# A third value buffer for the recurrent scans, and cross attention moved in among them

## The edit

There are three replicated buffers instead of two: the third lies where quantized activations are kept (for chunk 0 elsewhere). The scan function is split into states (the four scans) and outputs (the product with `r`). The states of unit 0 stand ahead of the last scaling of the feed-forward, its outputs ahead of the rounding, and the states of unit 1 between the two gates. `f_decayed` (an Exp of ScalarE, which the scans read) moves into the last Hadamard transform, and GpSimd's product of unit 0 moves to the end of the turn before. In the scanning turn, the first row tile's attention weights are transposed ahead of the selector matmuls of unit 6, half of its products with the values stand between those of units 6 and 7, and half after. The attention values are now loaded from ScalarE's queue, each half after two groups of exponentials.

```diff
-        vrep = mix
...
+        def vrep(n, u):
+            if u % 3:
+                return mix[u % 3 - 1]
+            at = SL if isinstance(n, int) and n == 0 else XQ
+            return area(at, 1024).rearrange("p (c t) -> p c t", c=4)
...
-            def repeat_values(n, units):
+            def repeat_values(n, units, after=None):
                 for u in units:
                     m, vg = u // 4, u % 4
                     if u == 0:
+                        if after is not None:
+                            sp.wait_ge(*after)
+                        sp.wait_ge(*read_out("front", n, "v", 1))
+                    elif u == 1:
                         sp.wait_ge(*filled("front", n, "r"))
-                    if u == 1:
+                    elif u == 2:
                         sp.wait_ge(*filled("front", n, "g", 1))
-                    if u >= 2:
-                        sp.wait_ge(s["scanned"], 7 * n + u - 1)
+                    else:
+                        sp.wait_ge(s["scanned"], 7 * n + u - 2)
...
                     ship(6)
+                    sp.wait_ge(s["scanned"], 7)
                     load_matrix(0, range(1, 3))
                     ship(7)
-                if cross_now:
-                    for half in range(2):
-                        load_v(k, back[0], half)
...
-                    repeat_values(number(ahead), range(0, 4))
+                    repeat_values(number(ahead), range(0, 4), (s["asum_done"], 24) if quantize_now else None)
...
+            def k_attend(n, i, parts):
                 job = use("back", n, "xo", i)
+                for h in parts:
+                    if h % 4 == 0:
+                        pe.wait_ge(*read_out("back", n, "at", i, h // 4))
+                        if i == 0:
+                            pe.wait_ge(s[f"v_in{h // 4}"], 16 * n + 16)
...
+                if scan:
+                    f_reduce(n, range(0, 1))
                 if cross_now:
                     k_turn(k)
                 if scan:
                     f_bonus(n)
-                    f_reduce(n, range(0, 1))
...
-                if scan:
-                    f_reduce(n, range(6, 8))
                 if cross_now:
                     k_attn_turned(k, 0)
+                if scan:
+                    f_reduce(n, range(6, 7))
+                if cross_now:
+                    k_attend(k, 0, range(0, 4))
+                if scan:
+                    f_reduce(n, range(7, 8))
                 if quantize_now:
                     fold(7)
                 if cross_now:
                     k_attn_turned(k, 1)
-                    k_attend(k, 0)
+                    k_attend(k, 0, range(4, 8))
                 if scan:
                     f_var(n)
                 if cross_now:
-                    k_attend(k, 1)
+                    k_attend(k, 1, range(0, 8))
...
+            def load_v(n, b, k):
+                act.wait_ge(*filled("back", n, "sc", 1, k))
+                nc.scalar.dma_start(gv[:, k, :, :], vd[b, :, 4 * k:4 * k + 4, :]).then_inc(s[f"v_in{k}"], 16)
...
                 turned(1)
+                if between is not None:
+                    f_decayed(between)
                 product(0)
...
-                    k_exp(k, SCORES)
-                if cross_now:
-                    k_attn_turned(k, 0)
+                    k_exp(k, SCORES[0:2])
+                    load_v(k, back[0], 0)
+                    k_exp(k, SCORES[2:4])
+                    load_v(k, back[0], 1)
+                    for i in range(CT):
+                        k_attn_turned(k, i)
...
-                    f_scan(n, b, h, range(1, 3))
+                    f_scan(n, b, h, range(2, 3))
...
                     k_scores(k, 1, 1)
+                    k_sums(k, 0)
                 if scan:
                     f_scan(n, b, h, range(6, 7))
                 if cross_now:
-                    k_sums(k, 0)
+                    k_sums(k, 1)
...
+                if ahead:
+                    f_states(p, *ahead, 0)
                 if back:
                     k_scale_y(k, 1)
...
                     f_bonus(p)
+                    f_outputs(p, ahead[1], 0)
...
                     f_gate(p, 0)
-                if ahead:
+                    f_states(p, *ahead, 1)
                     f_gate(p, 1)
...
-                    f_scan(p, *ahead, range(0, 1))
+                    f_outputs(p, ahead[1], 1)
...
-                    f_products(n, range(0, 6))
+                    f_products(n, range(1, 6))
                     f_bonus(n, 0)
                     f_products(n, range(6, 8))
+                if cross_now:
+                    k_attn(k, 0)
+                if scan:
                     f_bonus(n, 1)
                 if cross_now:
-                    for i in range(CT):
-                        k_attn(k, i)
+                    k_attn(k, 1)
...
                     add_x(p, "g")
+                    f_products(p, range(0, 1))
```

More of the change, by code:

```diff
@@ L205, in part @@
                 at += w
+        def vrep(n, u):
[3 more added lines that the diff above has]
+            return area(at, 1024).rearrange("p (c t) -> p c t", c=4)
+        VREP_USES = [3, 3, 2]
         class Stat:
@@ L273, in decoder_layer @@
                  "stats_f", "aggr_f", "std_f", "rstd_f", "nmr_f", "xn_f", "stats_b", "aggr_b", "std_b", "rstd_b", "nmr_b", "xn_b",
-                 "edge", "kept", "delta_done", "xz_done", "mixed", "mixed_k", "gtanh", "rkb_done", "vrep_in0", "vrep_in1",
+                 "edge", "kept", "delta_done", "xz_done", "mixed", "mixed_k", "gtanh", "rkb_done", "vrep_in0", "vrep_in1", "vrep_in2",
                  "kv_ready", "s0_set", "scanned", "rs_ready", "carried",
@@ L347, in repeat_values @@
                     if u == 0:
+                        if after is not None:
+                            sp.wait_ge(*after)
+                        sp.wait_ge(*read_out("front", n, "v", 1))
+                    elif u == 1:
                         sp.wait_ge(*filled("front", n, "r"))
-                    if u == 1:
+                    elif u == 2:
                         sp.wait_ge(*filled("front", n, "g", 1))
-                    if u >= 2:
-                        sp.wait_ge(s["scanned"], 7 * n + u - 1)
+                    else:
+                        sp.wait_ge(s["scanned"], 7 * n + u - 2)
                     for vv in (0, 2, 1, 3):
                         row = 64 * (vv // 2) + 2 * (vv % 2) + vg % 2
-                        sp.dma_start(vrep[u % 2][:, vv, :],
+                        sp.dma_start(vrep(n, u)[:, vv, :],
                                      vT[row:row + 61:4, 2 * m + vg // 2, :].unsqueeze(1).to_broadcast([16, HK, C])
-                                     ).then_inc(s[f"vrep_in{u % 2}"], 16)
+                                     ).then_inc(s[f"vrep_in{u % 3}"], 16)
             def load_v(n, b, k):
@@ L640, in k_attn_turned @@
                     last.then_inc(done, 1)
[L642 to L646, removed]
-                job = use("back", n, "xo", i)
-                pe.wait_ge(job.freed, job.before)
-                ps, done = job.bank, job.full
-                group(ps[:], [(cross(n).aT[i][:, h, :], gv[:, h // 4, h % 4, :]) for h in range(NPAIR)]).then_inc(done, 1)
+            def k_attend(n, i, parts):
+                job = use("back", n, "xo", i)
+                for h in parts:
[3 more added lines that the diff above has]
+                            pe.wait_ge(s[f"v_in{h // 4}"], 16 * n + 16)
+                    if h == 0:
+                        pe.wait_ge(job.freed, job.before)
+                    last = mm(job.bank[:], cross(n).aT[i][:, h, :], gv[:, h // 4, h % 4, :], start=(h == 0), stop=(h == 7))
+                if h == 7:
+                    last.then_inc(job.full, 1)
             def k_quantized(n):
@@ L834, in turn @@
                     k_attn_turned(n, 1)
-                    k_attend(n, 0)
+                    k_attend(n, 0, range(0, 8))
                 if ahead:
@@ L840, in turn @@
                 if cross_last:
-                    k_attend(n, 1)
+                    k_attend(n, 1, range(0, 8))
                 if ahead:
@@ L1034, in k_silu, with k_hadamard @@
                     f(sl[:, j % 2, :], ps[:], ACT.Silu, scale=sg[:, i:i + 1]).then_inc(free, 1)
-            def k_hadamard(n, i):
+            def k_hadamard(n, i, between=None):
                 def turned(j):
@@ L1090, in turn @@
                     fold(7)
-                if cross_now:
-                    k_attn_turned(k, 1)
                 if ahead:
@@ L1161, in turn @@
                     f_projected(p, "v", vT[:, 2:4, :], 1)
+                if ahead and not back:
+                    f_decayed(p)
                 if quantize_now:
@@ L1164, in turn @@
                 if back:
-                    k_hadamard(k, 1)
+                    k_hadamard(k, 1, p)
                 if back:
@@ L1168, in turn @@
                 if ahead:
-                    f_decayed(p)
                     f_gate(p, 0)
```

(54 more changed lines are left out.)

## The program it belongs to

```
def step(S, inp):
    rt, kt, vt, dt = inp
    kv = kt[..., :, None] * vt[..., None, :]
    ot = jnp.einsum('bhk,bhkv->bhv', rt, S + bonus[None, :, :, None] * kv)
    return (S * dt[..., :, None] + kv, ot)
...
attn = jax.nn.softmax(scores, axis=-1)
ctx_c = jnp.einsum('bhsl,bld->bhsd', attn, kv_rope)
...
intermediate = jax.nn.silu(gate) * up
return h_bitlinear(intermediate, w_down)
```

## Baseline

| What (profiled execution) | Value |
|---|---|
| time of the profiled execution, and its span | 1507.92 us, 1505.5 us |
| TensorE matmul (PE) busy | 1161.0 us, 77% |
| VectorE (DVE) busy | 908.7 us, 60% |
| ScalarE (ACT) busy | 549.8 us, 37% |
| GpSimd (POOL) busy | 318.6 us, 21% |
| mean granted TensorE clock, share of full | 0.889 |
| one scan (L1370), one output product (L1378) | 733 ns, 1220 ns |
| one key-value product on GpSimd (L1700) | 2368 ns |
| median time to landing: replicated values, one half of the attention values | 2.4 us, 5.3 us |

### One profiled run, no edit

The page is one execution under the profiler, slowest core; times in us unless marked ns, Lnnn a source line. Parts: engine busy times, 40 slices in busy tenths (PEclk is TensorE's granted clock), DMA queues, the critical chain, the costliest instruction groups (busy, mean ns, idle before and its releaser), DMA issues.

```text
span 1505.5 us, 15344 instructions
## 1 busy us (share of the span) xinstructions
PE 1161.0 (77%) x4982; PEld 703.0 (47%) x4982; DVE 908.7 (60%) x1432; ACT 549.8 (37%) x1240; POOL 318.6 (21%) x200
## 2 busy tenths in 40 slices
PE   6881856075698979896989798879897899787665
PEld 3561433054245734672467346634663466334343
DVE  4522733266956684758476857575767676675353
ACT  2110112334244524442444344334433454345342
POOL 0111210112511151115112511241124213401000
PEclk9986968588799989997999899979998999898877
DMA  7434443343410141014101410141023102220000
GB/s 287 166 139 143 148 145 128 114 158 131 154 56 1 32 165 56 0 45 154 56 1 43 154 56 0 45 154 56 1 65 132 56 1 84 98 84 28 14 1 14
DMA packets 63609, 126.76 MB, mean 84 GB/s; under 512 B 5408, under 2 KB 38432, under 8 KB 59040
## 3 DMA queue, kind: packets, MB, share of 16 engines
q1 hardware_dynamic: 63520, 125.66, 24.1%
HBM read 71.12 MB, written 20.97 MB: 61 GB/s over the span
## 4 chain that ended last, share of the span: by engine, by line
PE 37%; DVE 25%; DMA 10%; issue 9%; ACT 8%; SPq 7%; POOL 5%; DVEq 0%; ACTq 0%; POOLq 0%
PE bank L424 23%; DVE work L1370 7%; PE bank L694 4%; DMA work<-work 4%; DMA wf<-in_pairs 4%; POOL work L1700 4%; DVE work L1480 3%; SPq L330 3%; SPq L357 3%; DVE work L1479 2%; PE bank L685 2%; ACT work L897 2%; PE bank L638 2%; DMA work<-in_ffn 2%; ACT work L908 2%
## 5 line engine op out<-in xcount | busy, mean ns | idle before, releaser
L424 PE MATMUL bank<-work,wp 128*128 128x256 f32 (+2 forms) x1024 | 249.9, 400 | 32.4 <-DVE work L1323 17.9
L424 PE MATMUL bank<-gv,work 128*128 128x512 f32 x512 | 234.5, 607 | 0.0
L424 PEld LDWEIGHTS bank<-work,wp 128*128 128x128 f32 (+2 forms) x1024 | 188.9, 189 | 88.3 <-issue 48.6
L1700 POOL TENSOR_TENSOR work<-work 128x1024 f32<-128x1024 f32 x64 | 151.5, 2368 | 307.6 <-DMA work<-work 307.6
L1370 DVE TENSOR_TENSOR_SCAN work<-bank,work 128x256 f32<-128x256 f32 x256 | 171.3, 733 | 60.7 <-POOL work L1700 56.5
L424 PE MATMUL bank<-wf,work 128*128 128x512 bf16 (+1 forms) x800 | 196.9, 400 | 11.8 <-issue 4.5
L580 PE MATMUL bank<-work,wp 128*64 128x256 f32 x512 | 89.0, 482 | 114.3 <-DVE work L1378 113.4
L1692 POOL TENSOR_TENSOR work<-work 128x512 f32<-128x512 f32 x64 | 75.4, 1200 | 400.0 <-DVE work L1323 400.0
L424 PEld LDWEIGHTS bank<-gv,work 128*128 128x128 f32 x512 | 95.9, 193 | 115.5 <-issue 113.0
L424 PEld LDWEIGHTS bank<-wf,work 128*128 128x128 bf16 (+1 forms) x800 | 81.0, 104 | 119.3 <-issue 23.7
L1003 ACT ACTIVATE work<-bank,st 128x64 f32<-128x64 f32 x256 | 76.1, 328 | 142.5 <-DVE st L1415 142.5
(11 more groups left out here) (137 smaller groups left out, 1490.5 us busy)
## 6 DMA issues: line engine op xcount, KB each, us to landing
work<-work SPq DMA_DIRECT2D x256, 128.0 KB, 2.4
gv<-g_scratch SPq DMA_DIRECT2D x16, 1024.0 KB, 7.6
gv<-v_scratch SPq DMA_DIRECT2D x16, 1024.0 KB, 5.3
wf<-in_pairs SPq DMA_DIRECT2D x8, 1792.0 KB, 17.6
v_scratch<-wf SPq DMA_DIRECT2D x32, 256.0 KB
g_scratch<-gv SPq DMA_DIRECT2D x8, 1024.0 KB, 16.5
work<-in_ffn SPq DMA_DIRECT2D x6, 1088.0 KB, 5.0
work<-in_ffn SPq DMA_DIRECT2D x3, 1920.0 KB, 7.1
```

The source lines that it names most:

```text
L424: last = mm(dst, l, r, start=(n == 0), stop=(n == len(pairs_) - 1), **kw)
L1700: g.tensor_tensor(vrep[u % 2], vrep[u % 2], kT[:, m, :].unsqueeze(1).to_broadcast([P, 4, C]), ALU.mult).then_inc(s["kv_ready"], 1)
```

## Timing with the edit

Change in run time: -3.2%.

The changed kernel took 1459.0 us (median of four runs, 1456.8 to 1462.0) against 1506.7 us (four runs), a ratio of 0.9677 with a 95% interval of 0.9665 to 0.9689: 48 us faster. The profiled execution, the fastest of the four, took 1456.8 us, its span is 1455.0 us (50.5 us less than the profiled span before), and the mean granted clock of TensorE rose from 0.889 to 0.906.

The account below looks back on a forecast made before the run. It took the kernel to be bound by the order in which TensorE and VectorE hand a turn to each other. 2.5 and 4 us a turn, 6.5 in 7 turns, gave 45 us; less 10 us, that meant 1471 us, range 1455 to 1492.

Parts of the forecast that it names:

- 45 us for the two moves: Gates and attention products: earlier scans and moved attention together win 6.5 us in 7 turns, 45 us.
- 10 us taken off: Deducted for the chunk whose third buffer waits for weight magnitudes, value loads among copies, and a lower granted clock: 10 us.
- Earlier scans: VectorE at the gates: 6.6 us of states and output fill idle time; unit 2 at 827, not 829.52, 2.5 us a turn.
- 0.8 forecast: Feed-forward's last scaling on VectorE: waits for scan 0 and the Exp in the Hadamard transform, about 0.8 us.
- 1.5 had been allowed for: VectorE ahead of the second gate: scaling waits about 0.8 us, output 0 holds the rounding about 0.7 us.
- VectorE is busy without a break, so the third buffer adds little.: VectorE's scans after unit 2: no idle time left, so the third buffer adds little; no size given.
- its way to the other side: TensorE's in-order queue: late normalization and values hold units 6 and 7 by 7.5 us a turn; 1513 us, slower 0.06.
- Attention behind the scans: TensorE's waits for units 6 and 7: 4.9 us of transposes and products move in, 4 us a turn remain.
- forecast 1: TensorE before unit 7: the half product runs about 1 us past the point where unit 7 is ready.
- 6.5 had been forecast: Each of 7 turns: scans and attention together win 6.5 us, before the 10 us taken off.

## Afterwards

### Why the prediction was right in sum, and where it was wrong

The direction and the places were right; 1471 us were forecast and 1459.0 measured, 12 us more gained than forecast.

**The main cause.** TensorE idled behind the recurrence, and work that had followed it now fills that time or starts earlier: its idle time ahead of the selector matmuls fell from 114.3 to 58.3 us, of which 23.8 us came back ahead of the transposes. With TensorE's attention order put back alone the kernel took 1485.6 us (26.6 us lost). With the scans of units 0 and 1 put back behind the gates alone it took 1477.4 us (18.4 us lost). With both put back it took 1499.8 us, 41 of the 48 us. The other 7 us (8 by the ratios of the runs) stayed with the third buffer and the new orders on GpSimd and ScalarE, not told apart further.

**The sum.** Forecast were 45 us for the two moves and 10 us taken off. Undone one at a time the moves are worth 26.6 and 18.4 us, which is 45 again, and undone together 41 us. So the 12 us are the 10 taken off and the 7 of the parts that stayed, less the 4 by which the two moves together fall short of 45. That the two moves came so near their sum is in part luck, as errors inside them cancel: below are a scan term that was too small and a cost at the start that it lacked.

**Earlier scans, forecast 2.5 us a turn.** The mechanism was right, the term too small: in the turn that was compared unit 2 led by 3.4 us and unit 7 by 3.8 us, and over six turns the early scans won 4.0 us each. What the term lacked is a cost in chunk 0, whose turn has no feed-forward: its gates now stand behind a scan for which VectorE waits 33.76 us, and the chunk's output projection starts 3.9 us later than with the scans put back. Their costs in the other turns were as forecast or less: the feed-forward's last scaling came 0.7 us later (0.8 forecast), and the second gate 1.0 us later where 1.5 had been allowed for.

**"VectorE is busy without a break, so the third buffer adds little."** This step was wrong. It looked at the scans alone, and there the lead of the copies is indeed worth 1.1 us in the turn that was compared. But GpSimd multiplies the last value copy first and normalizes the attention weights behind it, in the order written, and the change put TensorE's transposes of those weights ahead of selector matmuls. With the copies held back by one unit the transposes waited 6.34 us in place of 2.54 us, and the kernel took 1489.0 us, 30 us lost. With the attention order put back as well, the same hold cost only 8 us by the ratios, give or take 5. The PSUM page of the Trainium skill (PSUM — Partial Sum Buffer, Engine vs sequencer instructions) says that the queues of ScalarE, VectorE and GpSimd are strict FIFO and that matmuls start in program order. The traces agree: with the copies held back VectorE had unit 6 ready at 842.05 us, but its selector matmuls started at 845.49, behind transposes that waited for GpSimd, and those of unit 7 started 4.3 us later than in the changed kernel. The forecast had this mechanism only as its way to the other side, at 7.5 us a turn for late values and late normalization; the third buffer's lead kept it down to 2.54 us. The forecast counted no wait for the normalization and gave the buffer no value; that its attention term held nonetheless is luck.

**Attention behind the scans, forecast 4 us a turn.** Measured 4.8 us up to the variance, in the turn that was compared: 8.6 us of lead, less 3.8 from the scans. The half product held unit 7 by 1.3 us (forecast 1), and still paid: with the first row tile's products put back whole behind unit 7 the kernel took 1478.9 us, 19.9 us lost. What the term lacked is clock, both ways. Before, the selector matmuls of units 6 and 7 took 1.98 us each behind idle times of 2.8 us; behind the half product those of unit 7 take 1.08 us. Against this, the output projection took 8.84 in place of 7.15 us in three of the seven turns, 5 us in all.

**10 us off for the weight turn, value loads and the clock.** Mis-sized. The six later turns won 7.95 us each, with the value loads and the clock in them, where 6.5 had been forecast before anything was taken off, and the mean clock rose from 0.889 to 0.906 in place of falling. Of the three reasons only the first shows a loss. With both moves put back, the turn in which the first copy waits for the weight magnitudes took 188.5 us against 185.1 before, 3.4 us; how much of it is that wait stays open, as it was not tried by itself and the diff has a second new wait there, for the scans, ahead of a weight load.

### What to carry to other kernels

Work that is moved ahead of something critical in an in-order queue brings its own producers onto the critical path: follow them back through every queue (here TensorE, GpSimd, the copy queue) before calling a buffer idle. Ask of an extra buffer who comes behind its consumer in the consumer's queue, not only whether the consumer waits. An order that fills idle time in some turns can cost in one where there is none to fill, as the early scans did in chunk 0. Filling idle time in TensorE pays twice where it keeps the clock up (here 11 us less of busy time), and splitting a group of matmuls to fit a gap can pay even if it overruns the gap a little (here by 1.3 us).

### What the runs showed of the hardware

**The clock followed idle time, but not by its length alone.** Stretches of the kernel before (window, length, then busy us of TensorE's matmuls, its weight loads, VectorE, ScalarE and GpSimd with their counts, granted clock, DMA share, GB/s): the waits around unit 6, and the output projection:

```profile
852.94:857.70 4.76, 1.98 (x8) 0.77 (x8) 4.61 (x10) 0.00 (x0) 3.80 (x3) 0.50 0.99 410
...
880.05:887.20 7.15, 7.15 (x16) 2.95 (x16) 3.63 (x15) 4.63 (x7) 0.00 (x0) 1.00 0.77 286
```

The same view of the changed kernel: unit 7 behind the half product and on to the variance, then, in a second fence, the last and the last but one of the seven output projections:

```profile
838.00:843.38 5.38, 5.38 (x26) 2.94 (x26) 2.42 (x8) 3.65 (x6) 0.00 (x0) 1.00 0.00 0
```

```profile
1273.82:1280.97 7.15, 7.15 (x19) 3.20 (x20) 4.49 (x16) 3.33 (x5) 0.00 (x0) 1.00 0.76 281
1134.93:1143.70 8.77, 8.77 (x18) 3.73 (x19) 4.47 (x16) 4.63 (x7) 0.00 (x0) 0.81 0.63 232
```

At 0.50 TensorE runs at 1.2 GHz, at 1.00 at 2.4. Behind 2.76 us of idle time the selector matmuls ran at 0.50, and behind the half product, with no idle time, at 1.00. The projection always follows about 2 us of idle time, and yet it took 8.84 us (granted 0.81 in the turn shown) in three turns of the changed kernel and 7.15 us in four, while with the attention order put back it took 7.15 us in all seven. Why the same idle time lowers the clock in one turn and not in the next stays open.

**An Exp moved among the copies takes its table load along.** The kernel before has the same load, behind the transform (at 812.45, 1.28 us), and the count of loads is unchanged. ScalarE in the changed kernel's last Hadamard transform:

```profile
783.85 1.09 ACT L1066 ACTIVATE work<-bank 128x512 f32<-128x512 f32 x2 [5.08 <-PE bank L699]
784.96 1.28 ACT L975 ACT_TABLE_LOAD   x1
786.25 0.60 ACT L975 ACTIVATE bank<-work 128x512 f32<-128x512 f32 x1
```

From the end of the copies to the start of the Exp 1.3 us pass. The Trainium skill (ScalarE: Activation LUTs, What ACT_TABLE_LOAD costs) gives about 1283 ns for the load and about 1380 ns of drain beside it, 2.66 us for a switch. The trace agrees on the load (1.28 us) and shows no drain here, so for this switch 1.3 us hold. They are part of why the last scaling came 0.7 us later: it started 0.21 us after the scan of unit 0 had ended, released by ScalarE's last copy.
